# One schedule for attention and experts, with the tiles of rows picked while the counts still grow

## The chip, the core and the metric

The kernel runs on one core of a Trainium2 chip. The time is the device time of one launch in microseconds. The core has a matrix engine (TensorE, "PE" in the profile, its weight loads "PEld"), VectorE ("DVE"), ScalarE ("ACT"), GpSimd ("POOL") and SyncE ("SP", which here only issues transfers). They run side by side and meet through semaphores. Each executes its own list of instructions in order.

## The reference, cut to what matters

`x` is 32 blocks of 128 tokens of width 256 (4096 tokens), `ctx` the same shape. There are 16 heads of width 16, and 8 experts with a hidden width of 1024.

```python
xn = layernorm(x)
scores = einsum('bthd,bshd->bhts', xn * scale, ctx * scale)
x  = x + softmax(scores) @ ctx @ w_proj.T + b_proj           # attention, per block
xf = layernorm(x).reshape(4096, 256)
expert_idx = argmax(xf @ Wr.T + br, -1)                      # one expert for each token
h   = relu(einsum('td,efd->etf', xf, W1) + b1[:, None, :])
y   = einsum('etf,edf->etd', h, W2) + b2[:, None, :]
out = x + y[expert_idx, arange(4096)]                        # all in float32
```

## The kernel before, in words

The kernel has two programs, one after the other, each with a block of instructions for each engine.

**Attention (L252 to L646).** The work is a pipeline over 32 blocks of tokens. In "step" s each engine does one stage of several blocks: `s.has(lag)` asks whether block s - lag exists. Steps run from -7 to 36; steps 8 to 23 are a hardware loop of four steps a round (`walk`), so semaphore values and addresses come from registers there, and the others are written out. For one block the stages are: load x (lag -7), statistics on DVE (-6), the root on POOL (-5), the normalised q on ACT (-4), its transposition on PE (-3), first scores on PE (-2, the second `pairings` call, L457), their row maximum on DVE (`smax`, L519), the maxima turned (L437) and added to q (L583), scores again with the maximum subtracted (lag 0, L428), the exponential on ACT (L372), the product with V (lag 1, L416), turned back (L445), divided by the sums (L600), turned once more into `o_t`, the projection (lag 2, L421 and L423), residual and statistics (L532), the second layernorm, the router's logits (lag 3, L473), the argmax (lag 4), the rank of each token within its expert (L466, L467), and (lag 5) a scatter by GpSimd of the row to `routed` in HBM (L331), a region of rows for each expert. Both kinds of scores use the same four PSUM banks, `scores`: the first scores must have been reduced before the second kind overwrite them, and those must have been read by the exponential before the next first scores. In the steps before 32, SP also loads one chunk of 512 KB of the experts' weights a step (L281), until all of W1 and W2 lie in SBUF (`w_sb`).

**Between.** After the last block the tokens of each expert are counted (L478). DVE works out tables (L625 to L646): which expert each of 39 tiles of 128 rows belongs to, and at which row it begins. Pad rows are written behind each expert's region (L250). 39 tiles suffice for any counts (32 + 8 - 1).

**Experts (L666 to L829).** A second pipeline over the 39 tiles, steps -3 to 40, with steps 4 to 35 a loop. Stages: load the tile's rows (L684), layernorm again (L794, L799, L801, POOL's root L696, L816), the tile's W1 copied by DVE from `w_sb` to `w_now` (L782), transposition (L738), its copy by ACT `t_nt` (L714), first layer (L763, 16 matmuls for 8 chunks of the hidden width, to the four banks `scores` in two halves), relu by ACT (L723, 8 of them), second layer (L753, 8 matmuls), residual (L823) and the scatter of the result (L699). PE's order in a step is: turn the next tile, second layer of the tile before, first layer of this one. On PE the expert's number is read into a register before the second layer's waits.

Of the kernel before, what the change touches and what calls it, by code (L numbers as in the profile page):

```python
# [50 lines left out]
for _name, _n in (("ident", P), ("before", P), ("region", E), ("taken_first", E), ("count_back", E), ("expert", E),  # L51
                  ("full_rows", TOK // P), ("tile", TILES), ("tile_row", TILES), ("lane", 1), ("power", 1), ("round", 1),
                  ("part0", 1), ("part1", 1), ("part2", 1)):
    CONST_COLS[_name] = (CONST_WIDTH, CONST_WIDTH + _n)
    CONST_WIDTH += _n


RING = (("q", -3), ("n", 3), ("o", 1))
UNROLL = 4
FIRST_A, LAST_A = -7, NB + 4  # L60
LOOP_A = (2, 6)
FIRST_F, LAST_F = -3, TILES + 1
LOOP_F = (1, 9)


def uses_before(step):
    return sum(1 for s in range(FIRST_A, step) for _, lag in RING if 0 <= s - lag < NB)


STEADY = uses_before(UNROLL * LOOP_A[0]) - len(RING) * UNROLL * LOOP_A[0]  # L70


class Step:


    def __init__(self, round_, place, count):
        self.round, self.place, self.count = round_, place, count
        self.fixed = isinstance(round_, int)
        self.number = UNROLL * round_ + place

    def has(self, lag, least=0):

        return not self.fixed or least <= self.number - lag < self.count
# [4 lines left out]
    def side(self, lag, n=2):  # L88

        return (self.place - lag) % n  # L90

    def turn(self, lag, n=2):

        return UNROLL // n * self.round + (self.place - lag) // n

    def ring(self, name, back=0):

        at = [n for n, _ in RING].index(name)
        if not self.fixed:
            return self.number * len(RING) + (STEADY - back * len(RING) + at)  # L100
        s = self.number - back
        return uses_before(s) + sum(1 for _, lag in RING[:at] if 0 <= s - lag < NB)

    def bank(self, name):
        if self.fixed:
            return self.ring(name) % 2
        return (self.place * len(RING) + STEADY + [n for n, _ in RING].index(name)) % 2


def walk(engine, first, last, loop, count, body):  # L110

    for s in range(first, UNROLL * loop[0]):
        body(Step(s // UNROLL, s % UNROLL, count))
    with engine.Fori(loop[0], loop[1]) as round_:
        for place in range(UNROLL):
            body(Step(round_, place, count))
    for s in range(UNROLL * loop[1], last + 1):
        body(Step(s // UNROLL, s % UNROLL, count))
# [20 lines left out]
def build(nc, x, ctx_rows, ctx_heads, w_proj_t, b_proj, wr_t, b_r, experts, b1_cols, b2, consts, out):  # L139
# [4 lines left out]
    with ExitStack() as ctx:  # L144
        def sb(name, shape, dt, where=None):
            return (where or ctx).enter_context(nc.sbuf_tensor(name, shape, dt))
# [4 lines left out]
        def sems(name):  # L151
            return [sem(f"{name}{i}") for i in range(2)]


        psum_s = ctx.enter_context(nc.psum_tensor("scores", [P, H, P], F32))
        psum_r = [ctx.enter_context(nc.psum_tensor(f"transfer{i}", [P, 512], F32)) for i in range(2)]
        psum_m = [ctx.enter_context(nc.psum_tensor(f"sums{i}", [P, 512], F32)) for i in range(2)]
# [4 lines left out]
        def const(name):  # L162
# [5 lines left out]
        ones_bf = sb("ones_bf", [P, P], BF16)  # L168
        b_proj_parts = sb("b_proj_parts", [P, D], BF16)
        w_proj_sb = sb("w_proj_sb", [P, KC, D], F32)  # L170
        wr_sb = sb("wr_sb", [P, KC, E], F32)
        b1_sb = sb("b1_sb", [P, E, FC], F32)
        w_sb = sb("w_sb", [P, 4 * E, F], F32)


        taken = sb("taken", [P, E], BF16)
        pad = sb("pad", [P, ROW], F32)
# [4 lines left out]
        cst_in = sem("cst_in")  # L182
        consts_in = sem("consts_in")
        consts_set = sem("consts_set")
        experts_in = sem("experts_in")
        spare_written = sem("spare_written")
        counted, plan, pads_placed, pads_out, tables = (
            sem("counted"), sem("plan"), sem("pads_placed"), sem("pads_out"), sem("tables"))
        x_in, k_in, row_out = ([sem(f"{n}{i}") for i in range(4)] for n in ("x_in", "k_in", "row_out"))
        v_in, xr_in = sems("v_in"), sems("xr_in")  # L190
        stats1, root1, shift1, norm1 = sem("stats1"), sem("root1"), sem("shift1"), sem("norm1")
        scores_done, row_max = sem("scores_done"), sem("row_max")
        max_turned, max_added = sem("max_turned"), sem("max_added")
        shifted_done, exp_done = sem("shifted_done"), sem("exp_done")
        ring_full, ring_read = sem("ring_full"), sem("ring_read")
        pv_done, pv_read, back_done = sem("pv_done"), sem("pv_read"), sem("back_done")
        recip_done, o_done = sem("recip_done"), sem("o_done")
        proj_done, x2_done = sem("proj_done"), sem("x2_done")
        stats2, root2, shift2, norm2 = sem("stats2"), sem("root2"), sem("shift2"), sem("norm2")
        logits_done, logits_read = sem("logits_done"), sem("logits_read")  # L200
        choice, hot_done = sem("choice"), sem("hot_done")
        rank_done, taken_done, place, place_done = sem("rank_done"), sem("taken_done"), sem("place"), sem("place_done")
        number_set = sem("number_set")

        CHAIN = 3
        CONSTS_IN = 16 * 5
        CONSTS_SET = 9
        NUMBERS = 9
        SMALL = 384
        QUAD = 4  # L210

        a = ExitStack()
        with a:
            b_proj_sb = sb("b_proj_sb", [P, D], F32, a)
            b_r_sb = sb("b_r_sb", [P, E], F32, a)
            x_sb = [sb(f"x_sb{i}", [P, D], F32, a) for i in range(4)]
            q_pad = [sb(f"q_pad{i}", [P, PER, GROUPS, ROWS], F32, a) for i in range(2)]
            q_t = [sb(f"q_t{i}", [P, PER, P], F32, a) for i in range(4)]
            k_t = [sb(f"k_t{i}", [P, PER, P], F32, a) for i in range(4)]
            smax = sb("smax", [P, GROUPS, ROWS], F32, a)  # L220
            p_t = sb("p_t", [P, H, P], F32, a)
            v_one = [sb(f"v_one{i}", [P, H, DH + 1], F32, a) for i in range(2)]
            xr_sb = [sb(f"xr_sb{i}", [P, D], F32, a) for i in range(2)]
            pv_t = sb("pv_t", [P, H // QUAD, P], F32, a)
            o_sb = sb("o_sb", [P, H, DH], F32, a)
            o_t = sb("o_t", [P, KC, P], F32, a)
            row = [sb(f"row{i}", [P, ROW], F32, a) for i in range(4)]
            x2n = sb("x2n", [P, D], F32, a)
            x2n_t = sb("x2n_t", [P, KC, P], F32, a)
            st1, st2 = sb("st1", [P, 6], F32, a), sb("st2", [P, 6], F32, a)  # L230
            mv1, mv2 = ([sb(f"mv{n}{i}", [P, 2], F32, a) for i in range(2)] for n in (1, 2))
            ve1, ve2 = ([sb(f"ve{n}{i}", [P, 1], F32, a) for i in range(2)] for n in (1, 2))
            rs1, rs2 = ([sb(f"rs{n}{i}", [P, 1], F32, a) for i in range(2)] for n in (1, 2))
            nm1, nm2 = ([sb(f"nm{n}{i}", [P, 1], F32, a) for i in range(2)] for n in (1, 2))
            recip = sb("recip", [P, H], F32, a)
            logits = sb("logits", [P, E], F32, a)
            top = sb("top", [P, E], F32, a)
            top_at = sb("top_at", [P, E], U32, a)
            top_f = sb("top_f", [P, 1], F32, a)
            hot = [sb(f"hot{i}", [P, E], BF16, a) for i in range(2)]  # L240
            spot_x = sb("spot_x", [P, E], F32, a)
            spot_f = sb("spot_f", [P, 1], F32, a)
            spot_i = [sb(f"spot_i{i}", [P, 1], U32, a) for i in range(4)]

            def pad_experts(queue, which):

                queue.wait_ge(pads_placed, 1)
                for e in which:
                    first = queue.value_load(pad_row[0:1, e:e + 1], min_val=0, max_val=SPARE)  # L249
                    queue.dma_start(routed[bass.ds(first, P), :], pad[:, :]).then_inc(pads_out, 16)  # L250

            block = a.enter_context(nc.Block())  # L252

            @block.sync
            def _(sp):
                def step(s):
                    if s.has(-1):
                        sp.wait_ge(scores_done, s.item(-1) + 1)
                    if s.has(-7):
                        p = s.side(-7, 4)  # L260
                        if s.fixed and s.has(-7, 4):
                            sp.wait_ge(norm1, s.item(-7) - 3)
                        sp.dma_start(x_sb[p][:, :], x_rows[bass.ds(s.item(-7) * P, P), :]).then_inc(x_in[p], 16)
                        if s.fixed and s.item(-7) == 0:
                            sp.dma_start(cst[:, :], consts).then_inc(cst_in, 16)
# [215 lines left out]
            def _(dve):  # L481
# [29 lines left out]
                def step(s):  # L511
                    if s.fixed and s.number == -5:
                        prepare()
# [379 lines left out]
```

## Time and profile before

| | us |
|---|---|
| median of 3 runs | 579.71 (578.97 to 580.81) |
| the profiled execution, its own time | 581.87 |
| its span, first to last instruction | 579.9 |
| PE busy | 508.8 |
| DVE busy | 317.0 |
| ACT busy | 249.4 |
| POOL busy | 157.4 |

A profile holds one execution. "Busy" is the time in which an engine executes, "idle before" the gap ahead of an instruction with what ended it. Matmul records overlap their neighbours somewhat, since their ends are modelled. An fp32 matmul shows as two records.

### The profile page before, as it was taken

What the parts mean: (1) busy time and instruction counts of PE and PEld (TensorE: products, weight loads), DVE (VectorE), ACT (ScalarE), POOL (GpSimd) and SP (SyncE); (2) the same over time, 40 slices, a digit from 0 to 9 for tenths busy, and PEclk for the clock granted to TensorE, in tenths of its full rate; (3) what the DMA queues carried; (4) which work ended last, traced back from release to release, by engine and by line L of the source; (5) the groups of instructions that cost most, each with busy time, mean ns of one, the idle gap of its engine ahead of it and who ended that gap; (6) DMA issues with size and microseconds to landing.
All of it is one profiled execution on the core that took longest, in us unless ns stands there. A gap on an engine that the chain in (4) does not pass through costs nothing.

```text
span 579.9 us, 16873 instructions
## 1 busy us (share of the span) xinstructions
PE 508.8 (88%) x5791; PEld 451.5 (78%) x5792; DVE 317.0 (55%) x1096; ACT 249.4 (43%) x576; POOL 157.4 (27%) x284
## 2 busy tenths in 40 slices
PE   1689988888888899874299999999999999999995
PEld 0567777777777777753289999999999999999994
DVE  5567777777777777734454444444444444444420
ACT  2346666666666666531033333333333333333331
POOL 3111333333333332223012222222222222222211
PEclk9799999999999999975599999999999999999999
DMA  3456655565665655511501111111111111111000
GB/s 108 128 167 169 187 184 185 183 183 183 183 183 180 187 169 167 167 49 47 190 21 38 37 38 37 34 37 35 37 35 37 36 37 37 31 37 34 28 5 0
DMA packets 34661, 55.56 MB, mean 96 GB/s; under 512 B 5309, under 2 KB 24256, under 8 KB 34496
## 3 DMA queue, kind: packets, MB, share of 16 engines
q1 hardware_dynamic: 29664, 45.41, 26.4%
q0 software_dynamic: 3408, 8.66, 3.9%
q10 hardware_dynamic: 1552, 1.00, 0.7%
q8 instruction: 24, 0.39, 0.3%
q14 instruction: 13, 0.11, 0.1%
HBM read 45.14 MB, written 10.82 MB: 96 GB/s over the span
## 4 chain that ended last, share of the span: by engine, by line
PE 79%; ACT 10%; DVE 3%; DMA 3%; issue 2%; ACTq 1%; POOL 1%; SPq 0%; POOLq 0%; DVEq 0%
PE scores L763 24%; PE sums L753 23%; PE scores L402 13%; ACT p_t L372 10%; PE sums L416 5%; PE sums L423 5%; PE sums L473 3%; PE transfer L394 2%; PE transfer L738 2%; DVE smax L519 1%; PE sums L421 1%; DMA routed<-row,spot_i 1%; DMA b_sb<-in_b_cols 1%; ACTq L249 0%; DMA routed<-pad 0%
## 5 line engine op out<-in xcount | busy, mean ns | idle before, releaser
L723 ACT ACTIVATE hid<-scores,b_now 128x128 f32<-128x128 f32 x312 | 88.8, 368 | 178.7 <-PE scores L763 178.7
L763 PEld LDWEIGHTS scores<-t_nt,w_now 128*128 128x128 f32 x1248 | 147.2, 194 | 2.8 <-ACT t_nt L714 0.9
L763 PE MATMUL scores<-t_nt,w_now 128*128 128x128 f32 x1248 | 147.6, 277 | 0.5 <-ACT t_nt L714 0.5
L753 PE MATMUL sums<-w_sb,hid 128*128 x624 | 141.2, 379 | 0.7 <-ACT hid L723 0.7
L753 PEld LDWEIGHTS sums<-w_sb,hid 128*128 128x128 f32 x624 | 115.5, 190 | 15.0 <-issue 0.9
L782 DVE COPY w_now<-w_sb 128x2048 f32 x39 | 47.9, 1228 | 98.0 <-PE scores L763 94.3
L519 DVE TENSOR_REDUCE smax<-scores 128x16 f32<-128x2048 f32 x32 | 73.3, 2292 | 41.0 <-PE scores L402 41.0
L372 ACT ACTIVATE p_t<-scores 128x2048 f32<-128x2048 f32 x32 | 60.1, 1877 | 55.1 <-PE scores L402 55.1
L696 POOL TENSOR_TENSOR rs<-ve,cst 128x1 f32<-128x1 f32 x39 | 22.0, 564 | 208.9 <-DVE ve L801 208.9
L402 PE MATMUL scores<-k_t,q_t 32*128 32x128 f32 x1024 | 39.4, 292 | 23.2 <-ACT p_t L372 23.2
L402 PEld LDWEIGHTS scores<-k_t,q_t 32*128 32x128 f32 x1024 | 33.4, 194 | 30.7 <-issue 17.1
L699 POOL DMA_INDIRECT out<-t_out,t_id x39 | 43.0, 1104 | 26.6 <-DVE t_id L824 19.7
L328 POOL TENSOR_TENSOR rs<-ve,cst 128x1 f32<-128x1 f32 x32 | 18.1, 565 | 112.9 <-DVE spot_i L551 67.8
L331 POOL DMA_INDIRECT routed<-row,spot_i x32 | 34.0, 1061 | 42.1 <-DVE spot_i L551 36.9
L402 PEld LDWEIGHTS scores<-q_t,k_t 32*128 32x128 f32 x1024 | 32.3, 190 | 13.7 <-issue 11.6
L402 PE MATMUL scores<-q_t,k_t 32*128 32x128 f32 x1024 | 38.5, 288 | 3.1 <-DVE smax L519 3.1
L823 DVE TENSOR_TENSOR t_out<-sums,t_res 128x256 f32<-128x256 f32 x39 | 16.6, 425 | 39.4 <-PE sums L753 39.4
L416 PE MATMUL sums<-p_t,v_one 128*17 128x128 f32 x1024 | 35.9, 283 | 0.0
L423 PE MATMUL sums<-w_proj_sb,o_t 128*128 128x256 f32 x128 | 34.7, 396 | 0.0
L394 PE MATMUL transfer<-cst,q_pad 128*128 128x128 f32 x128 | 22.7, 304 | 12.6 <-DVE b_proj_parts L509 11.5
L809 DVE TENSOR_TENSOR t_res<-t_in,b_sb 128x256 f32<-128x256 f32 x39 | 16.6, 427 | 24.2 <-issue 24.2
L394 PEld LDWEIGHTS transfer<-cst,q_pad 128*128 128x128 f32 x128 | 14.6, 150 | 16.5 <-issue 11.6
(103 smaller groups left out, 618.2 us busy)
## 6 DMA issues: line engine op xcount, KB each, us to landing
w_sb<-in_experts SPq DMA_DIRECT2D x32, 512.0 KB, 4.5
k_t<-in_ctx_heads SPq DMA_DIRECT2D x32, 256.0 KB, 2.9
t_in<-routed SPq DMA_DIRECT2D x39, 136.0 KB, 2.2
v_one<-in_ctx_rows SPq DMA_DIRECT2D x32, 136.0 KB, 2.9
x_sb<-in_x SPq DMA_DIRECT2D x32, 128.0 KB, 2.1
xr_sb<-in_x SPq DMA_DIRECT2D x32, 128.0 KB, 3.3
b_sb<-in_b SPq DMA_DIRECT2D x1, 1024.0 KB, 5.2
routed<-pad SPq DMA_DIRECT2D x5, 136.0 KB, 2.2
```

Source lines behind the costliest of these rows:

```text
L331: pool.indirect_dma_start(out=routed, out_offset=bass.IndirectOffsetOnAxis(ap=spot_i[r][:, 0:1], axis=0), in_=row[r][:, :], in_offset=None ...
L372: act.activation(p_t[:, :, :], psum_s[:, :, :], ACT.Exp, scale=SCALE).then_inc(exp_done, 1)
L394: last = pe.transpose(psum_r[s.bank(name)][:, P * c:P * c + P], part, ident)
L402: last = pe.matmul(psum_s[:, PER * j + g, :], left[rows, g, :], right[rows, g, :], start=True, stop=True)
L416: last = pe.matmul(psum_m[0][32 * j:32 * j + DH + 1, P * g:P * g + P], v_one[s.side(1)][:, h, :], p_t[:, h, :], start=True, stop=True)
L423: last = pe.matmul(psum_m[1][:, 0:D], o_t[:, c, :], w_proj_sb[:, c, :], start=False, stop=(c == KC - 1))
L519: dve.tensor_reduce(smax[:, :, DH:DH + PER], psum_s[:, :, :].rearrange("p (j g) s -> p j g s", j=GROUPS), AX.X, ALU.max).then_inc(row_max, 1)
L699: pool.indirect_dma_start(out=out_rows, out_offset=bass.IndirectOffsetOnAxis(ap=t_id[p][:, 0:1], axis=0), in_=t_out[p][:, :], in_offset=No ...
L723: act.activation(hid[p][:, c, :], psum_s[:, FC * p + c, :], ACT.Relu, bias=b1_now[p][:, c:c + 1]).then_inc(hid_read, 1)
L753: last = pe.matmul(psum_m[p][:, 0:D], hid[p][:, c, :], w2, start=(c == 0), stop=(c == FC - 1))
L763: last = pe.matmul(psum_s[:, FC * p + c, :], w_now[p][:, k, P * c:P * c + P], t_nt[p][:, k, :], start=(k == 0), stop=(k == KC - 1))
L782: dve.tensor_copy(w_now[q][:, :, :], w_sb[:, bass.ds(4 * e, 2), :]).then_inc(w1_set, 1)
```

## The change

The two programs become one. All steps, -7 to 57, are written out; there is no hardware loop. Tile i of the experts runs in step 16 + i, beside the blocks of attention that are left, and alone from step 37 on. `s.has_tile(lag)` asks whether tile s - 16 - lag exists.

```diff
-LOOP_A = (2, 6)
-FIRST_F, LAST_F = -3, TILES + 1
-LOOP_F = (1, 9)
+LEAD = 16
+PICK_AHEAD = 3
+FULL_TILES = TILES - 2 * E + 2
+AFTER_A = NB + 1
+FIRST, LAST = -7, max(LEAD + TILES + 2, NB + 5)
...
-        psum_r = [ctx.enter_context(nc.psum_tensor(f"transfer{i}", [P, 512], F32)) for i in range(2)]
-        psum_m = [ctx.enter_context(nc.psum_tensor(f"sums{i}", [P, 512], F32)) for i in range(2)]
+        bank_s = ctx.enter_context(nc.psum_tensor("scores", [P, H, P], F32))
+        bank_h = ctx.enter_context(nc.psum_tensor("hidden", [P, 4, P], F32))
+        bank_v = ctx.enter_context(nc.psum_tensor("weighed", [P, 512], F32))
+        bank_m = ctx.enter_context(nc.psum_tensor("mixed", [P, 512], F32))
+        bank_y = ctx.enter_context(nc.psum_tensor("second", [P, 512], F32))
```

DVE no longer builds the tables. In each step from 13 on it picks one tile: it takes the expert with the most rows not yet given out, on one partition, ten small operations woven between the others (`given` holds what was given; `counts` is the rank matmul's first row, or the final counts from step 37 on):

```diff
+    dve.tensor_tensor(avail[0:1, :], counts, given[0:1, :], ALU.subtract)
+    dve.max(most[0:1, :], avail[0:1, :])
+    dve.max_index(most_at[0:1, :], most[0:1, :], avail[0:1, :])
+    dve.tensor_copy(most_f[0:1, :], most_at[0:1, 0:1])
+    dve.tensor_scalar(chosen[0:1, :], const("expert")[0:1, :], most_f[0:1, 0:1], None, ALU.is_equal)
+    dve.tensor_tensor_reduce(given_x[0:1, :], chosen[0:1, :], given[0:1, :], 1.0, 0.0, ALU.mult, ALU.add, first_f[0:1, :])
...
+    dve.scalar_tensor_tensor(out=given[0:1, :], in0=chosen[0:1, :], scalar=float(P), in1=given[0:1, :],
+                             op0=ALU.mult, op1=ALU.add)
...
+    dve.tensor_copy(tile_row[0:1, i:i + 1], first_f[0:1, :]).then_inc(picked, 1)
```

SP loads the tile's rows when the scatters of the blocks so far have landed, and its W1 (1 MB) from HBM into one of three buffers, two steps ahead. W2 stays in SBUF, loaded in steps 0 to 15. Only the tiles from the 26th on (`FULL_TILES`) wait for the pad rows. The copy `w_now` by DVE is gone:

```diff
+                if s.has_tile(-2):
+                    i = s.tile(-2)
+                    sp.wait_ge(picked, 2 * (i + 1))
+                    for r in range(4):
+                        seen = rounds(min(s.item(7), NB - 1) - r, 4) + 1
+                        sp.wait_ge(row_out[r], 16 * seen)
+                    if i >= 4:
+                        sp.wait_ge(y_read, 2 * (i - 3))
+                    if i >= FULL_TILES:
+                        sp.wait_ge(pads_out, 16 * E)
+                        sp.wait_ge(spare_written, 16)
+                    first = sp.value_load(tile_row[0:1, i:i + 1], min_val=0, max_val=SPARE)
+                    sp.dma_start(t_in[i % 4][:, :], routed[bass.ds(first, P), :]).then_inc(t_loaded[i % 4], 16)
... (the loads of x, k_t, v_one, xr and W2, as before)
+                if s.has_tile(-2):
+                    i = s.tile(-2)
+                    if i >= 3:
+                        sp.wait_ge(hid_done, 2 * (i - 2))
+                    e = sp.value_load(tile_expert[0:1, i:i + 1], min_val=0, max_val=E - 1)
+                    sp.dma_start(w1_now[i % 3][:, :, :].rearrange("p k f -> p (k f)"),
+                                 w1_rows[bass.ds(e, 1)].rearrange("a p f -> (a p) f")).then_inc(w1_in[i % 3], 16)
-                dve.tensor_copy(w_now[q][:, :, :], w_sb[:, bass.ds(4 * e, 2), :]).then_inc(w1_set, 1)
```

The layernorm's factor and shift of each row are kept in two spare columns of the row that is scattered, so a tile needs no statistics of its own; one DVE operation normalises it. POOL's root of a tile is gone too:

```diff
-                        dve.bn_stats(st[:, :], t_in[p4][:, 0:D]).then_inc(t_ln, 1)
-                        dve.bn_aggr(mv[:, :], st[:, :]).then_inc(t_ln, 1)
-                        dve.tensor_scalar(ve[:, :], mv[:, 1:2], EPS, None, ALU.add).then_inc(t_ln, 1)
-                        pool.tensor_tensor(rs[:, :], ve[:, :], const("power"), ALU.pow).then_inc(t_root, 1)
+                    dve.tensor_scalar(t_n[t % 2][:, :], src[:, 0:D], src[:, D + 1:D + 2], src[:, D + 2:D + 3], ALU.mult, ALU.add).then_inc(t_ln, 1)
```

PE's order in a step of the new kernel, with its waits, in short form (`first_layer` and `second_layer` are the matmuls of before, four chunks a call; `turn` is a row of transpositions):

```
has(1):       wait exp_done(s-1), v_in;  if s > 16: wait o_read(s-2), max_added(s)     -> product with V
has_tile(1):  wait y_read (tile before); if s <= 33: wait t_turned_read (this step's tile)
              e = pe.value_load(tile_expert[...]);  wait hid_read                     -> second_layer(i, 0, e)
has(0):       wait max_added(s), row_max(s+1)                                         -> pairings (second scores)
has(2):       wait o_read(s-2), logits_read(s-4)                                      -> projection
has(1):       wait pv_read                                                            -> turned back
has_tile(0):  wait t_turned_read, w1_in, hid_read                                     -> first_layer(i, 0, bank_h)
has(-3):      wait norm1, x2_done(s-2)                                                -> q turned
has_tile(1):                                                                          -> second_layer(i, 1)
has(-1):      wait row_max, o_done (before step 16: o_read)                           -> maxima turned
has(3):       wait norm2, q_read                                                      -> x2n turned
has(-2):      wait exp_done(s), q_read, k_in                                          -> pairings (first scores)
has_tile(0):  wait hid_read                  -> first_layer(i, 1, bank_h; bank_s from step 32 on)
has(1):       wait o_done, max_added(s+1)                                             -> o turned
has(4), (3):  wait hot_done, n_read                                                   -> rank, logits
has_tile(-1): wait t_ln                                                               -> next tile turned
```

ACT's order in a step: `pv_t`, `q_pad`, `x2n`, exponential, relu of the first half, `q_t`, `x2n_t`, relu of the second half, `o_t`, `t_nt`. On DVE the row maximum (`smax`) moves from the start of a step to its end, and the argmax chain now stands ahead of the residual of L532.

## Rows read from the trace of the kernel before

**Rows 1.** The page: busy time of PE, and its granted clock in 40 slices.
```profile
PE 508.8 (88%) x5791; PEld 451.5 (78%) x5792; DVE 317.0 (55%) x1096; ACT 249.4 (43%) x576; POOL 157.4 (27%) x284
PEclk9799999999999999975599999999999999999999
```

**Rows 2.** Stretches: window, busy time (instructions) per engine, PEclk, DMA share, GB/s.
```profile
60.00:224.00 164.00, 146.34 (x2679) 121.94 (x2673) 124.71 (x475) 103.22 (x156) 63.87 (x134) 1.00 0.59 181
...
138.22:253.30 115.08, 101.04 (x1841) 83.67 (x1841) 83.06 (x316) 70.08 (x105) 40.73 (x84) 1.00 0.56 172
253.30:273.20 19.90, 13.38 (x79) 10.01 (x79) 6.90 (x55) 4.26 (x9) 7.00 (x13) 0.50 0.08 29
286.70:290.80 4.10, 4.07 (x20) 4.07 (x21) 1.57 (x4) 0.00 (x0) 0.31 (x1) 0.52 0.26 92
290.80:573.00 282.20, 280.85 (x1931) 263.92 (x1929) 120.19 (x378) 99.21 (x350) 62.96 (x75) 1.00 0.11 33
```

**Rows 3.** Waits of PE: total us, times, longest.
```profile
PE scores L402 <- ACT p_t L372: 23.2, 30, 1.1
```

**Rows 4.** The chain that ended last: start us, us, what.
```profile
93.94 1.00 PE sums L416 x32
...
138.22 1.00 PE sums L416 x32
...
231.25 1.17 PE scores L402 x32
...
238.46 1.17 PE scores L402 x32
```

**Rows 5.** Timeline of one attention step: start us, us, engine, line, operation [idle before].
```profile
198.31 1.03 PE L423 MATMUL sums<-w_proj_sb,o_t 128*128 128x256 f32 x4
...
199.27 1.17 PE L402 MATMUL scores<-q_t,k_t 32*128 32x128 f32 x32
199.38 0.42 DVE L532 TENSOR_TENSOR row<-sums,xr_sb 128x256 f32<-128x256 f32 x1 [0.28 <-PE sums L423]
...
200.07 0.16 DVE L553 MAX8 top<-logits 128x8 f32<-128x8 f32 x1
...
200.38 0.66 PE L394 MATMUL transfer<-cst,q_pad 128*128 128x128 f32 x4
...
200.51 1.88 ACT L372 ACTIVATE p_t<-scores 128x2048 f32<-128x2048 f32 x1 [1.59 <-PE scores L402]
...
200.98 0.60 PE L445 MATMUL sums<-cst,pv_t 128*128 128x128 f32 x4
...
202.44 1.17 PE L402 MATMUL scores<-k_t,q_t 32*128 32x128 f32 x32 [0.65 <-ACT p_t L372]
...
203.68 2.29 DVE L519 TENSOR_REDUCE smax<-scores 128x16 f32<-128x2048 f32 x1 [1.15 <-PE scores L402]
...
204.40 1.07 PE L416 MATMUL sums<-p_t,v_one 128*17 128x128 f32 x32
```

**Rows 6.** Timeline of one tile step.
```profile
442.70 3.73 PE L763 MATMUL scores<-t_nt,w_now 128*128 128x128 f32 x32
...
446.47 1.14 ACT L723 ACTIVATE hid<-scores,b_now 128x128 f32<-128x128 f32 x4 [0.65 <-PE scores L763]
446.49 3.62 PE L753 MATMUL sums<-w_sb,hid 128*128 x16
...
447.49 0.40 ACT L714 ACTIVATE t_nt<-transfer 128x256 f32<-128x256 f32 x1
```

**Rows 7.** Waits around L809, DVE: cause, total us, times.
```profile
  issue: 24.2, 38
```

**Rows 8.** Timeline at the end of the span.
```profile
572.88 0.42 DVE L823 TENSOR_TENSOR t_out<-sums,t_res 128x256 f32<-128x256 f32 x1 [6.54 <-PE sums L753]
```

**Rows 9.** The page's transfers: target, source, queue, count, size, us from issue to landing.
```profile
w_sb<-in_experts SPq DMA_DIRECT2D x32, 512.0 KB, 4.5
...
b_sb<-in_b SPq DMA_DIRECT2D x1, 1024.0 KB, 5.2
```

More of the change, by code:

```diff
@@ L92, in turn @@
[L92 to L107, printed above, removed]
@@ L110, in walk, with has_tile, tile @@
[L110 to L118, printed above, removed]
+    def has_tile(self, lag, least=0):
+        return least <= self.number - LEAD - lag < TILES
+    def tile(self, lag):
+        return self.number - LEAD - lag
@@ new lines, in build @@
+        k_t = [sb(f"k_t{i}", [P, PER, P], F32) for i in range(4)]
+        smax = sb("smax", [P, GROUPS, ROWS], F32)
+        p_t = sb("p_t", [P, H, P], F32)
+        v_one = [sb(f"v_one{i}", [P, H, DH + 1], F32) for i in range(2)]
+        xr_sb = [sb(f"xr_sb{i}", [P, D], F32) for i in range(2)]
+        pv_t = sb("pv_t", [P, H // 4, P], F32)
+        o_sb = sb("o_sb", [P, H, DH], F32)
+        o_t = sb("o_t", [P, KC, P], F32)
+        row = [sb(f"row{i}", [P, ROW], F32) for i in range(4)]
+        x2n = sb("x2n", [P, D], F32)
@@ L468, in step @@
-                    if s.has(3):
-                        pe.wait_ge(ring_read, s.ring("n") + 1)
-                        if s.has(3, 1) and not s.has(1):
-                            pe.wait_ge(logits_read, s.item(3))
-                        for c in range(KC):
-                            last = pe.matmul(small[:, E:2 * E], x2n_t[:, c, :], wr_sb[:, c, :], start=(c == 0), stop=(c == KC - 1))
-                        last.then_inc(logits_done, 1)
-                walk(pe, FIRST_A, LAST_A, LOOP_A, NB, step)
@@ new lines, in step @@
+                if s.has(3):
+                    pe.wait_ge(n_read, s.item(3) + 1)
+                    if s.has(-3):
+                        pe.wait_ge(q_read, s.item(-3) + 1)
+                    for c in range(KC):
+                        last = pe.matmul(small[:, E:2 * E], x2n_t[:, c, :], wr_sb[:, c, :], start=(c == 0), stop=(c == KC - 1))
+                    last.then_inc(logits_done, 1)
+                if s.item(4) == NB:
+                    pe.wait_ge(taken_done, NB)
+                    pe.matmul(small[:, 0:E], ones_bf[:, :], taken[:, :], start=True, stop=True).then_inc(counted, 1)
@@ new lines, in step @@
+                if s.has_tile(-1):
+                    i = s.tile(-1)
+                    pe.wait_ge(t_ln, i + 1)
+                    if s.turn_in_y_bank():
+                        if i == 0:
+                            pe.wait_ge(n_read, s.item(4) + 1)
+                        if i >= 2:
+                            pe.wait_ge(y_read, 2 * (i - 1))
+                        bank, first = bank_y, D
+                    else:
+                        bank, first = bank_v, 0
+                    turn(bank, first, [t_n[i % 2][:, P * c:P * c + P] for c in range(KC)]).then_inc(t_turned, 1)
@@ L832, in constants @@
+            for n in range(FIRST, LAST + 1):
+                step(Step(n))
 def constants():
```

1162 lines of the change are left out of this document (570 added, 592 removed).

## The prediction, made before the changed kernel ran

> **What bounds the kernel now.** I read the page first. PE is busy 508.8 of 579.9 us and no other engine more than 55% [rows 1], so the question is where PE is idle or slow. The clock row answers half of it: it dips in two of 40 slices, in the middle of the span [rows 1]. I then cut the span into stretches [rows 2]. There the reader is to see three stages with different limits. From 290.8 to 573 PE is busy all the time at the full clock: the tiles are bound by PE. From 60 to 224 it is busy 146.3 of 164 us (89%): attention is nearly bound by it. From 253.3 to 290.8 the granted clock is 0.50 to 0.52, the lower level (1.2 GHz). The last attention work ends at 273.2, the first tile's matmul starts at 286.7, and between them PE has nothing: counts, tables, pad rows and first loads are one chain. Third, the waits: inside attention PE mostly waits for the exponential, 23.2 us in 30 waits [rows 3]. Last, the chain and one step in time order [rows 4, 5] give a period of (138.22 - 93.94)/6 = 7.38 us inside the loop, and 238.46 - 231.25 = 7.21 in steps written out.
>
> So of PE's 71 idle us, 14 lie at the start, some 25 between the programs, some 0.7 a step in attention, and 7 at the end.
>
> **The sum.** I split the new span at the start of step 16 (the product with V of block 15), which in the trace of before is 138.22 [rows 4].
>
> *Up to step 16.* Mostly attention alone, in another order. Four things meet the four banks of scores in a ring: the first scores (1.17 us), the maximum (2.29), the second scores (1.17), the exponential (1.88) [rows 5]. Their sum is 6.5; with four hand-overs of about 0.07 (the maximum starts at 203.68, 0.07 after the scores of 202.44 end) it is 6.8, a floor. Before, PE puts o turned, rank, logits, product with V and projection between first and second scores (from 203.61 - 7.21 = 196.40, the end of the first scores one period earlier, to 199.27: 2.9 us), which covers the maximum, and too little under the exponential, hence the idle 0.65. After, the projection moves behind the second scores. Between first and second scores stand now 2.9 - 1.08 = 1.8 us of work under 2.29 + 0.14 = 2.43 of maximum, an idle 0.6. Under the exponential stand projection 1.08, turned back 0.45, q turned 0.52, maxima 0.2, x2n turned 0.3, that is 2.6 us over 2.0: no wait for it any more. The q turn now also waits for the residual (0.42 and two hand-overs behind the projection, with the turn back of 0.45 as cover): 0.1. The step becomes 1.1 + 2.43 + 1.1 + 2.6 + 0.1 = 7.3. Against 7.21 in five steps before the loop that is +0.5, against 7.38 in eight steps of the loop -0.6. In steps 13 to 15 the pick adds ten small operations at 0.07 to 0.16 (one such operation is in [rows 5]) to a DVE that this order leaves little slack, since its last item is now the row maximum: 0.5 a step, +1.5. Step 16 starts at 138.2 + 1.4 = 139.6, with 0.2 to 1.5 us a DVE-late step as bounds: 138 to 143.
>
> *PE's work from there.* It doesn't change in amount. Attention: 101.0 us to 253.3 at the full clock, then 13.4 at half clock, which are 6.7 at full [rows 2]: 107.7. Tiles: 280.9 + 4.1 x 0.52 = 283.0 [rows 2], or 7.25 each for 39. Together 390.7. PE always has the other program's matmuls, so no half clock after the start. In the drain of attention (steps 32 to 36) each stage waits a step for the next, and a step has at least 7.25 us of tile work, which covers the root on POOL, the second layernorm and the argmax; before, they stood bare.
>
> *What PE still waits for in steps 16 to 32.* Count from the end of a step's second half of the first layer. ACT does four relus (0.12 + 1.14 [rows 6]), then `o_t` (0.38, like `t_nt`'s 0.40 [rows 6]): 1.65 with the overlap of neighbours. PE has o turned 0.28, rank and logits 0.6, tile turned 0.35: 1.2. Then the product with V waits for `o_t`: 0.5 idle. Behind that wait on PE stands all of the step, and ACT's `pv_t` waits for it. `t_nt` follows at 2.05, while PE does the product (1.0): hidden. Then the expert's number is read into a register, behind two waits. PE's own trace shows no such gap in the tile stage, where 3.7 us of matmuls are queued ahead of it; DVE, which has nothing queued, shows 24.2/38 = 0.64 us in front of L809 [rows 7]. Bounds 0 and 0.64; the product with V is 64 short instructions in 1.07 us, a thin cover, and I take 0.3. Everything else is early by more than a microsecond when I lay the step out: the row maximum ends 0.5 after the count starts and is needed at 4.9; exponential at 8.0, needed at 12.3; residual at 7.7, needed at 9.4. DVE has about 5.5 + 1.3 + 1.5 us of 14.6 and ACT 4.7 + 3.0. So a step is 6.5 + 7.25 + 0.8 = 14.6 us, 16 of them lose 12.8. Bounds: 0 (all hidden) and 1.8 (both in full, and one hand-over more late), 0 and 29 us.
>
> The Trainium skill (TensorE: Matmul & The Clock Gate, architectural detail on queue depths) gives TensorE a queue of 64 instructions, so that its sequencer can run ahead. By it the register read is hidden behind the product with V too and the sum falls by 16 x 0.3 = 5 us; the full PE of the tile stage [rows 2] agrees, the mixed step no row shows, and I keep the 0.3.
>
> *Tile steps alone, 33 to 54.* Order and margins: relu of the second half, then `t_nt`, is 0.12 + 1.14 + 0.4 + two hand-overs = 1.8, against PE's turn (0.3) and half a second layer (3.62/2 [rows 6]) = 2.1: hidden, by 0.3 us. If that cover is missed it costs up to 0.3 x 22 = 7. The copy `w_now` was off the path. The pads (four stores each on ACT and SP in step 37) stand in front of ACT's relu with about 4 us of PE work as cover, and the rows that need them are loaded from step 39: nothing.
>
> *W1 from HBM.* A tile step moves 1024 + 136 + 128 KB, 1.32 MB in 7.25 us: 182 GB/s. Attention moved 181 GB/s with the DMA engines 0.59 busy [rows 2], and 1 MB landed in 5.2 us, 512 KB in 4.5 beside other traffic [rows 9]. W1 is asked for some 16 us before use. Hidden.
>
> *The end.* Last second layer to end of span, as before: 579.9 - 572.9 = 7.0 [rows 8].
>
> Sum: 139.6 + 390.7 + 12.8 + 7.0 = 550.1 for the span. The profiled execution took 581.87 with a span of 579.9, and the median of the runs shown is 579.71, 0.2 below that span; so the median after is put at 550. The gain of 30, seen from the other side: of the 434.7 us from 138.2 to the last matmul, 14.0 + 13.2 + 13.5 + 2.0 + 1.3 = 44.0 are idle or lost to half clock (the five stretches from 138.22 to 573 [rows 2]); all of it goes, and 12.8 + 1.4 come back.
>
> **Rivals.**
>
> A, as summed: 550, own range 542 to 558. Chance 0.55.
>
> B, the mixed steps pack fully: ACT ends `o_t` in time and the register read is hidden. For it: PE shows no idle in 282 us of tiles. Against: `o_t` stands behind four relus. 550 - 13 = 537. Chance 0.17.
>
> C, the mixed steps are bound by hand-overs, not PE: single banks for hidden, product, projection and second layer, each freed by one engine that works in order. For it: in attention PE already waits in almost every step. Against: the margins above. At 1.8 us a mixed step and 0.3 us a tile step: 550 + 16 + 7 = 573. Chance 0.2.
>
> D, the other side: W1's stream becomes the bound in steps 33 to 54. If 1 MB beside rows and scatters costs twice the 4.5 us of the 512 KB [rows 9], and the transfers of one queue don't overlap, a step lasts 9.0 instead of 7.25: 22 x 1.75 = 38 us, 588. It decides from 8.6 us a step (30/22 over 7.25), that is when the queue gives less than 1.32/8.6 = 153 GB/s. Against it: 181 GB/s at 0.59 busy. Chance 0.05.
>
> E, the change doesn't do what it says: tiles are picked, but a wait on scatters or pads stops the pipe around steps 16 or 37 to 39, and 10 us of the bare chain return: 560, within my range. Chance 0.03.
>
> **Numbers.** The time is A's, 550. The range goes from B's edge into C's: 537 to 572; outside are the better half of B, the worse part of C, and D, some 0.2. About 0.3% (1.7 us) is what a measurement here tells from no change. Faster by more than that: A, B, E and C but for its far tail: 0.92. Within: 0.02. Slower: D and that tail, 0.06.
>
> **What would show it.** A granted clock of 1.0 from about 40 us to the end. Tile matmuls starting near 150 us. Mixed steps of 14.6 us with PE's gap before the product with V, ended by ACT's `o_t`; a gap of 0 there speaks for B, several gaps a step for C. Tile steps of 7.25 with no gap; PE waiting for W1 is D. The attention steps before 13 at 7.3, with PE waiting for `smax` and no longer for `p_t`. Wrong would be a mixed step above 16 us, a tile step above 7.6, or a time above 572.

## The result, and where the time went

The changed kernel takes 565.65 us (565.45 to 566.38), the kernel before 579.34 beside it: a ratio of 0.976, interval 0.974 to 0.979. It is faster, by 13.7 us where 29.7 were forecast (579.71 - 550), and 565.65 lies inside the range of 537 to 572, in its upper part. The direction was right, the gain half as large. The profiled execution took 565.83, with a span of 564.0.

The page of the changed kernel, to be read against [rows 1] and [rows 9]: PE is busy 90%, the clock dips once and briefly, and W1's 39 loads of 1 MB land in 5.4 us.

```profile
PE 505.9 (90%) x5791; PEld 446.9 (79%) x5791; DVE 290.4 (51%) x1392; ACT 250.6 (44%) x576; POOL 130.5 (23%) x245
...
PEclk9999999999999999999999999998999999999998
...
w_now<-in_w_rows SPq DMA_DIRECT2D x39, 1024.0 KB, 5.4
```

Step 16 starts at 143.34 and the last second layer ends at 554.4. Three stretches between them, with the columns of [rows 2]:

```profile
143.34:385.50 242.16, 227.71 (x2729) 198.86 (x2728) 124.64 (x640) 114.98 (x261) 59.28 (x105) 1.00 0.44 141
385.50:392.00 6.50, 4.85 (x17) 3.88 (x18) 1.30 (x14) 1.22 (x4) 0.96 (x1) 0.74 0.60 202
392.00:554.40 162.40, 162.36 (x1124) 152.58 (x1122) 60.62 (x378) 57.34 (x200) 25.42 (x28) 1.00 0.48 163
```

The reader is to see three things. The tile stage is as full as before (162.36 of 162.40). The mixed stage is idle for 242.16 - 227.71 = 14.45 us. And in 6.5 us around one gap the clock is 0.74, a mean over full speed and the lower level of 1.2 GHz. The lower level lies wholly in busy time of PE. The gap, and the stretch at the lower level behind it:

```profile
387.15 3.04 PE L476 MATMUL second<-w_sb,hid 128*128 x8 [1.67 <-ACT t_nt L434]
...
387.94:391.35 3.41, 3.41 (x10) 2.57 (x9) 0.00 (x0) 0.00 (x0) 0.00 (x0) 0.50 0.58 231
```

PE's waits over the whole span (columns of [rows 3]) name nearly all of it. Of the 14.45 us, 11.7 are for `o_t`, 1.3 for `q_t` in step 16, and 0.7 are three gaps with no releaser:

```profile
PE scores L458 <- DVE smax L817: 13.0, 16, 2.5
PE weighed L490 <- ACT o_t L428: 11.7, 16, 0.8
...
PE mixed L450 <- ACT q_t L418: 3.7, 3, 1.7
PE mixed L450 <- DVE row L739: 2.4, 14, 0.2
...
PE second L476 <- ACT t_nt L434: 1.7, 1, 1.7
```

The long wait for the exponential of [rows 3] is gone, as laid out. In its place stand the row maximum (before step 16) and `o_t` (behind it). One mixed step in time order, columns of [rows 5]; the next product with V starts at 245.24, so the step lasts 14.79:

```profile
228.57 0.38 PE L450 MATMUL weighed<-cst,o_sb 128*128 128x128 f32 x2
...
228.77 1.14 ACT L389 ACTIVATE hid<-hidden,b_now 128x128 f32<-128x128 f32 x4 [2.70 <-PE hidden L466]
...
229.29 0.41 PE L450 MATMUL second<-cst,t_n 128*128 128x128 f32 x2
...
229.79 0.40 ACT L428 ACTIVATE o_t<-weighed 128x256 f32<-128x256 f32 x1
...
230.45 1.07 PE L490 MATMUL weighed<-p_t,v_one 128*17 128x128 f32 x32 [0.74 <-ACT o_t L428]
...
231.55 1.99 PE L476 MATMUL second<-w_sb,hid 128*128 x8
...
233.47 1.17 PE L458 MATMUL scores<-q_t,k_t 32*128 32x128 f32 x32
```

**The ledger.** Forecast and measured, in us, from the two profiled executions:

| term | forecast | measured | more |
|---|---|---|---|
| start of step 16 | 139.6 | 143.34 | 3.7 |
| PE's work from there, at full clock | 390.7 | 227.71 + (4.85 - 1.7) + 162.36 = 393.2 | 2.5 |
| PE idle from there | 12.8 | 14.45 + 1.65 + 0.04 = 16.1 | 3.3 |
| lost to the lower clock | 0 | 0.50 x 3.41 = 1.7 | 1.7 |
| last matmul to end of span | 7.0 | 564.0 - 554.4 = 9.6 | 2.6 |
| span to median | -0.2 | 565.65 - 564.0 = 1.65 | 1.8 |

The sum is 15.6, and the miss 565.65 - 550 = 15.65. Of the first term 1.1 is scatter between executions and not the kernel's: the first product with V starts at 30.40 in this profile, at 29.31 in that of the kernel before, and at 29.33 in a second profile of the changed kernel, whose step 16 starts at 142.25.

### The profile page after: what moved, and what is told of

It reads as the page before. It is cut to its first block, busy times and chain, and to the rows that moved or that the text cites. A ratio compares the mean times of both kernels' runs of the same rounds, so it can differ in the third digit from the quotient of the medians.

```text
span 564.0 us, 16280 instructions
## 1 busy us (share of the span) xinstructions
PE 505.9 (90%) x5791; PEld 446.9 (79%) x5791; DVE 290.4 (51%) x1392; ACT 250.6 (44%) x576; POOL 130.5 (23%) x245
## 4 chain that ended last, share of the span: by engine, by line
PE 80%; DVE 9%; ACT 6%; issue 3%; DMA 1%; ACTq 0%; POOL 0%; DVEq 0%; POOLq 0%
PE second L476 25%; PE hidden L466 18%; PE scores L458 13%; PE scores L466 7%; DVE smax L817 7%; PE mixed L518 5%; ACT hid L389 4%; PE mixed L450 3%; PE weighed L490 3%; PE weighed L450 2%; PE mixed L516 1%; DVE row L739 1%; DMA b_sb<-in_b_cols 1%; ACT o_t L428 1%; ACT p_t L408 1%
## 5 line engine op out<-in xcount | busy, mean ns | idle before, releaser
L476 PE MATMUL second<-w_sb,hid 128*128 x624 | 150.1, 384 | 3.0 <-ACT t_nt L434 1.7
L476 PEld LDWEIGHTS second<-w_sb,hid 128*128 128x128 f32 x624 | 113.1, 191 | 20.0 <-issue 7.6
L389 ACT ACTIVATE hid<-hidden,b_now 128x128 f32<-128x128 f32 x220 | 62.9, 369 | 127.8 <-PE hidden L466 124.3
L466 PE MATMUL hidden<-t_nt,w_now 128*128 128x128 f32 x880 | 108.6, 277 | 0.0
L466 PEld LDWEIGHTS hidden<-t_nt,w_now 128*128 128x128 f32 x880 | 104.2, 192 | 2.8
L389 ACT ACTIVATE hid<-scores,b_now 128x128 f32<-128x128 f32 x92 | 26.3, 368 | 48.6 <-PE scores L466 45.4
L490 PE MATMUL weighed<-p_t,v_one 128*17 128x128 f32 x1024 | 35.0, 278 | 11.7 <-ACT o_t L428 11.7
L466 PEld LDWEIGHTS scores<-t_nt,w_now 128*128 128x128 f32 x368 | 44.5, 192 | 1.0
L466 PE MATMUL scores<-t_nt,w_now 128*128 128x128 f32 x368 | 44.8, 275 | 0.0
L490 PEld LDWEIGHTS weighed<-p_t,v_one 128*17 128x17 f32 x1024 | 26.1, 98 | 16.3 <-issue 15.8
```

Source lines behind the costliest of these rows:

```text
L389: act.activation(hid[i % 2][:, n, :], src[:, c, :], ACT.Relu, bias=b1_now[i % 2][:, n:n + 1]).then_inc(hid_read, 1)
L466: last = pe.matmul(bank[:, c, :], w1_now[i % 3][:, k, f:f + P], t_nt[i % 2][:, k, :], start=(k == 0), stop=(k == KC - 1))
L476: last = pe.matmul(bank_y[:, 0:D], hid[i % 2][:, n, :], w2, start=(n == 0), stop=(n == FC - 1))
L490: last = pe.matmul(bank_v[32 * j:32 * j + DH + 1, P * g:P * g + P], v_one[b % 2][:, h, :], p_t[:, h, :], start=True, stop=True)
```

## The experiments

Theory 1 was that the miss is hand-overs (waits of one engine for another) and one cost that moved, each of which can be taken away by itself. Its rival was that two programs side by side slow each other, so that a wait taken away comes back elsewhere. Ratios are to the kernel before, run beside each.

### o_t before the relus

In ACT's step the relus of the second half go behind the two copies:

```diff
-                if s.has_tile(0):
-                    relu(s.tile(0), 1, bank_s if s.second_half_apart() else bank_h)
                 if s.has(1):
                     act.wait_ge(o_turned, s.item(1) + 1)
...
                 if s.has_tile(-1):
                     i = s.tile(-1)
                     act.wait_ge(t_turned, i + 1)
...
+                if s.has_tile(0):
+                    relu(s.tile(0), 1, bank_s if s.second_half_apart() else bank_h)
```

> The changed kernel, but ACT copies o_t and t_nt before the four relus of the second half instead of after them. Theory 1: in steps 17 to 32 PE's 0.74 us before the product with V is the wait for o_t, which stands behind 1.14 us of relus; nothing else is late. Then 16 x 0.74 = 12 us go, and with them the gap of 1.67 us ahead of the second layer in step 33 and the dip of the clock behind it, about 3 us: 551. Rival: the mixed step is long because two programs share PSUM, SBUF and transfers; another wait takes the place of this one: 562 to 565.

Measured: 555.53, ratio 0.961 (0.959 to 0.964), some 8.7 us less than the changed kernel at its ratio of 0.976. Two rows of this kernel's timeline (the product with V of the step before starts at 213.44, a period of 14.28):

```profile
227.72 1.07 PE L490 MATMUL weighed<-p_t,v_one 128*17 128x128 f32 x32
229.12 1.99 PE L476 MATMUL second<-w_sb,hid 128*128 x8 [0.33 <-ACT hid L389]
```

The 0.74 is gone and 0.33 has come up behind the product with V; 0.52 a step stay won. The releaser named, a relu, is the one that came last by the profile. The relus that this half of the layer needs were long done. What stands there is the register read. The kernel with all four edits, below, moves it, and its 0.33 is gone. The gap of step 33 is 1.34 instead of 1.67, and from 374 to 384 the granted clock stays 1.00. That the gap by itself brings the clock down is not shown: see the experiment on x2n's bank.

### The register read at the start of the step

```diff
+                if s.has_tile(1):
+                    pe.wait_ge(picked, 2 * (s.tile(1) + 1))
+                    e = pe.value_load(tile_expert[0:1, s.tile(1):s.tile(1) + 1], min_val=0, max_val=E - 1)
                 if s.has(1):
...
-                    e = pe.value_load(tile_expert[0:1, i:i + 1], min_val=0, max_val=E - 1)
                     second_layer(i, 0, e)
```

> The changed kernel, but PE reads the tile's expert into its register at the start of a step, before it waits for o_t, instead of between the product with V and the second layer. Theory 1: the first half of the second layer starts 1.92 us ahead of the next matmuls in a mixed step and 1.73 in a tile step, and a few steps show 0.20 to 0.25 of idle more, because the register read delays the first weight load: 16 x 0.2 = 3 us go, and some 0.6 of the gap in step 33: 3 to 5 us less than the changed kernel. Rival: the 0.2 belongs to the change from narrow to full matmuls and stays: no change.

Measured: 560.38, ratio 0.969 (0.963 to 0.974); the changed kernel once more on that chip 566.21, 0.978 (0.973 to 0.983). 5.8 us less at the centre, a little above the 3 to 5. By the two traces of that chip the way from the start of step 16 to the end of the last second layer is 5.0 shorter (406.24 after 411.26), and 1.7 of that is the stretch at the lower clock, which doesn't occur in this kernel's profile. The timeline of this kernel:

```profile
227.53 1.07 PE L493 MATMUL weighed<-p_t,v_one 128*17 128x128 f32 x32 [0.73 <-ACT o_t L428]
228.53 1.99 PE L476 MATMUL second<-w_sb,hid 128*128 x8
230.45 1.17 PE L458 MATMUL scores<-q_t,k_t 32*128 32x128 f32 x32
```

From the product with V to the second layer it is now 1.00 instead of 1.10. The second layer's 1.92 to the next matmuls stays, as the rival had it, so the read isn't its cause. That it belongs to the change from narrow to full matmuls fits the records, but no run isolates it. In step 33 the gap falls to 0.97. The read shows where a wait has only just been released: 0.10 beneath the wait for `o_t`, 0.33 once that wait is gone, and 0.7 in step 33, while the tile stage alone shows no gap (162.36 of 162.40). The Trainium skill (TensorE: Matmul & The Clock Gate, queue depths) gives TensorE a queue of 64 instructions; if its sequencer runs ahead as far, the read would be hidden. In the tile stage the trace agrees, in the mixed steps it doesn't.

### The first tile in step 28

```diff
-LEAD = 16
+LEAD = 28
```

> The changed kernel with the first tile in step 28 instead of 16; nothing else. Theory 1: a mixed step of 14.80 us is no shorter than an attention step (7.43) and a tile step (7.25) apart, 14.68, so mixing in itself gains nothing and the whole gain is the cover of the drain and the missing chain between the programs: 12 fewer mixed steps give -1.4, 564. Rival, the mixing itself is worth the idle that attention alone shows on PE (0.66 and 0.17 us a step): 12 x 0.83 = +10, 575.

Measured: 562.33, ratio 0.975 (0.972 to 0.978), the changed kernel 0.976: within what can be told apart. The rival's +10 is excluded. Mixing sixteen steps gained nothing over mixing four; the new waits ate all the idle of attention that it filled.

### The first tile in step 37

```diff
-LEAD = 16
+LEAD = 37
```

with the three waits at a first tile limited to 32 blocks, and one more wait on PE for the residual in steps 30 to 33, which the turn of x2n gave before.

> The changed kernel with the first tile in step 37, behind all attention (one wait of PE more, for the residual's read, in steps 30 to 33). No step is mixed; tiles are still picked in the steps and W1 is still streamed. Theory 1: against the first tile in step 28 the drain of attention stands bare again, as in the kernel before (13.2 us of idle and half clock in its last 20 us), less the mixed steps: 11 us more than there, 573. Rival: nearly all of the gain is the missing chain of counts, tables and first loads, 13.5 us before, and the bare drain costs little: 564.

Measured: 573.22, ratio 0.989 (0.984 to 0.994). That is 8.5 us more than with four mixed steps by the ratios and 10.9 by the medians, near the 11 of theory 1. Picking tiles in the steps and streaming W1, with nothing mixed, gives 0.989; covering the drain of attention (its last steps, in which ever fewer blocks are left) gives the rest, to 0.975. PE's waits in this kernel show the bare drain again, and a window of it the lower clock, which costs half of PE's busy 9.40 there:

```profile
PE hidden L466 <- issue: 2.5, 1, 2.5
PE hidden L450 <- DVE o_sb L778: 2.3, 2, 1.1
PE hidden L450 <- DVE q_t L807: 2.1, 2, 1.7
...
PE mixed L615 <- DVE taken L708: 1.5, 1, 1.5
PE mixed L604 <- DVE hot L731: 1.4, 1, 1.4
...
265.60:282.66 17.06, 9.40 (x46) 7.92 (x44) 10.25 (x88) 2.84 (x8) 5.04 (x7) 0.50 0.61 201
```

### The drain at the end

POOL ends its list with a drain. Its records last, in us:

| kernel | indirect transfers since the drain before | drain |
|---|---|---|
| before, between the programs | 32 | 2.69 |
| before, at the end | 39 | 3.24 |
| changed, at the end | 71 | 5.87 |

0.083 or 0.084 us each in all three.

```diff
+                if s.number == 46:
+                    pool.drain()
                 if s.has_tile(2):
```

> The changed kernel with one more drain of POOL in step 46, where POOL is idle for 6 us a step. Theory 1: the drain at the end takes 0.083 us for each indirect transfer since the last drain (3.24 us after 39 and 2.69 after 32 in the kernel before, 5.87 after 71 here), so that of the last takes 11 x 0.083 = 0.9 and 5 us go: 560.6. Rival: the last drain waits for the last transfer to land and the number before doesn't matter: 565.6, no change.

Measured: 561.29, ratio 0.972 (0.970 to 0.975). The last drain is 0.96 us, after 11 transfers. The one of step 46, after 60, is 6.18, where 0.083 each would give 5.0: in the middle of the stage a drain is dearer, and why is not shown. It lies in POOL's idle time, with PE full around it. In its profile the last second layer ends at 554.0 and the span at 558.8: 4.8 instead of 9.6, which is the forecast. The median gives 2.4 by the ratios, whose intervals leave up to 5. The cost is shown in the trace, its size in the time only roughly.

### x2n in the second layer's bank

In steps 15 and 16 x2n is turned in `bank_y`, with waits for the tile's turn there (`t_turned_read`, `n_read`).

```diff
-                    if s.number < LEAD - 1:
+                    if s.number <= LEAD:
                         bank = bank_y
```

> The changed kernel with x2n turned in the bank of the second layer also in steps 15 and 16, so that it doesn't wait for the copy of q_t. Theory 1: the waits of 0.67 and 1.33 us there go: -2. Rival: another hand-over in the same two steps takes their place: 0.

Measured: 561.68, ratio 0.969 (0.963 to 0.975), -4 us at the centre. In its trace the wait of 1.33 in step 16 is gone; in step 15 the turn of `o` now waits 1.10 for DVE's q_t instead (0.32 before). So one of the two waits came back in part elsewhere. From the start of step 15 to that of step 17 this kernel takes 19.63 instead of 21.23, so that 1.6 us are the edit's. Of the rest, 1.1 is the scatter at the start of the profile (29.30 against 30.40), and 1.7 is something else: in step 33 this kernel has the same gap of 1.67, yet no stretch at the lower clock behind it.

```profile
384.83 1.99 PE L476 MATMUL second<-w_sb,hid 128*128 x8 [1.67 <-ACT t_nt L434]
...
380.00:390.00 10.00, 8.33 (x61) 7.61 (x60) 3.53 (x31) 2.86 (x10) 2.60 (x4) 1.00 0.45 147
```

So the gap alone doesn't bring the clock down each time, and single executions differ by 1.7 us on that account.

### W1 twice

```diff
+                    if i >= 1:
+                        sp.wait_ge(more_in, 16 * i)
+                    sp.dma_start(w1_more[:, :, :].rearrange("p k f -> p (k f)"),
+                                 w1_rows[i % E]).then_inc(more_in, 16)
```

> The changed kernel, and behind each load of a tile's W1 another 1 MB of W1 into a buffer that nobody reads. Theory 1: the stream of W1 is hidden with room to spare. In the tile steps 182 to 208 GB/s keep the DMA engines 0.5 to 0.62 busy, so about 330 GB/s are to be had, and two times W1 needs 2.37 MB in 7.25 us, 327 GB/s: no change to +6 us. Rival D: the queue is near its bound already; a second 1 MB a step takes another 4 us or more beyond the step: +80 us.

Measured: 572.05, ratio 0.989 (0.982 to 0.995): 7.2 us above the changed kernel at the centre, just above the 0 to 6, with intervals that leave 2 to 12. From 400 to 550, with the columns of [rows 2], and the one long wait of PE in it:

```profile
400.00:550.00 150.00, 147.05 (x1007) 137.99 (x1006) 55.97 (x336) 51.28 (x181) 21.40 (x22) 0.99 0.84 302
...
PE second L483 <- DVE t_id L820: 2.6, 1, 2.6
```

302 GB/s at 0.84 busy, and PE still 98% busy. The wait of 2.6 is for DVE, which had itself waited 5.6 us for the load of a tile's rows: once, the fuller queue shows in that load. PE never waits for W1. A stretch at the lower clock follows. Rival D's +80 is out: W1's stream has nearly its own size in reserve, at a price of some 1%.

### The kernel before, written out

Both hardware loops of the kernel before replaced by written-out steps.

> The kernel before with both hardware loops written out; nothing else. Theory 1: an attention step in the loop takes 7.38 us and a written-out one 7.20, the tile step 7.25 in both: 16 x 0.18 = 2.9 us go from 579.3, 576.4. Rival: the 0.18 comes from something else in those steps and stays: 579.

Measured: 575.84, ratio 0.996 (0.994 to 0.998), 2.2 us of the 2.9 forecast. Its attention steps are 7.21 apart throughout, as in:

```profile
66.58 0.28 PE L416 MATMUL sums<-b_proj_parts,ones_bf 128*128 128x256 bf16 x1
73.79 0.28 PE L416 MATMUL sums<-b_proj_parts,ones_bf 128*128 128x256 bf16 x1
81.00 0.28 PE L416 MATMUL sums<-b_proj_parts,ones_bf 128*128 128x256 bf16 x1
```

Against that kernel the new order's 7.43 before step 16 is a loss of 0.22 a step, which the loop of the kernel before had hidden.

### All four edits, and when tiles begin

> The changed kernel with four edits: o_t and t_nt before the second half's relus, the register read at the start of PE's step, a drain of POOL in step 46, and the turn of x2n in the bank of the second layer also in steps 15 and 16 (its wait for q_t there was 0.67 and 1.33 us). Theory 1: -9 for the first as measured, -5 for the 0.33 us that the register read still shows in each mixed step once o_t is early, -2.6 to -4.9 for the drain, -2 for the bank: 545. Rival: hand-overs that were hidden come up in their place, and only the first and the drain count: 552.

Measured: 541.04, ratio 0.935 (0.930 to 0.940). The rival's 552 is excluded, and it is 4 below theory 1's 545. In the traces the way from step 16 to the end of the last second layer is 19.2 shorter (391.87 after 411.02), where the parts that lie in it sum to 16: together they are worth more than one by one. No wait of note comes back in the mixed stage:

```profile
140.00:375.00 235.00, 233.08 (x2780) 205.19 (x2777) 130.14 (x669) 117.72 (x269) 62.12 (x111) 1.00 0.48 154
```

99% busy, the second layer follows the product with V by 1.00, and the second layers of two steps are 13.88 apart:

```profile
222.12 1.07 PE L495 MATMUL weighed<-p_t,v_one 128*17 128x128 f32 x32
223.12 1.99 PE L478 MATMUL second<-w_sb,hid 128*128 x8
...
237.00 1.99 PE L478 MATMUL second<-w_sb,hid 128*128 x8
```

The same kernel with `LEAD = 28`:

> The kernel with the four edits (o_t early, register early, drain, bank) and the first tile in step 28 instead of 16. Theory 1: without the new waits a mixed step is 13.88 us, against 14.68 for an attention step and a tile step apart, so that mixing now is worth 0.8 a step: 12 x 0.8 = 9.6 us slower than with the first tile in step 16, 550. In the changed kernel the same edit took nothing away. Rival: when tiles begin doesn't matter here either: 541.

Measured: 552.21, ratio 0.954 (0.947 to 0.960), 11 us slower. Of that 1.0 is not the mixing's: with the tiles later, the last drain of POOL covers 23 transfers instead of 11 and takes 1.94 instead of 0.96. Over twelve steps the rest is 0.8 us a step, the idle of attention that was forecast. With the waits gone, mixing is worth that.

### The ring of attention

Up to step 15 ACT normalises x2n first in its step, and PE turns it under the row maximum:

```diff
                     last.then_inc(pv_done, 1)
+                if s.has(3) and s.number < LEAD:
+                    pe.wait_ge(norm2, s.item(3) + 1)
+                    turn(bank_y, 0, [x2n[:, P * c:P * c + P] for c in range(KC)]).then_inc(n_turned, 1)
```

> The kernel with the four edits, and up to step 15 x2n is normalised by ACT at the start of the step and turned by PE between the product with V and the second scores, where PE waits 0.66 us for the row maximum, instead of under the exponential, where PE has 0.6 us more work than the exponential lasts. Theory 1: the attention step is the ring of first scores, maximum, second scores and the longer of exponential and PE's work beneath it; 0.31 of that work moves under the maximum: 7.43 becomes 7.12, 13 steps give -4 us, 537. Rival: another wait (DVE's residual or the argmax chain ahead of it) sets the step: 541.

Measured: 539.49, ratio 0.931 (0.925 to 0.937), the fastest kernel of the study. PE's wait for the maximum falls to 0.21, the step to 7.21:

```profile
66.95 0.44 PE L457 MATMUL second<-cst,x2n 128*128 128x128 f32 x2
67.59 1.18 PE L465 MATMUL scores<-q_t,k_t 32*128 32x128 f32 x32 [0.21 <-DVE smax L833]
...
74.15 0.44 PE L457 MATMUL second<-cst,x2n 128*128 128x128 f32 x2
74.80 1.17 PE L465 MATMUL scores<-q_t,k_t 32*128 32x128 f32 x32 [0.21 <-DVE smax L833]
```

0.22 a step instead of 0.31: the first scores of the next block start 63.92 - 61.49 = 2.43 behind the end of the second scores instead of 65.62 - 62.98 = 2.64 in the changed kernel. The exponential isn't what they wait for yet: it ends at 63.50. What takes the missing 0.1 is not shown. Against the four edits alone the time moves by 0.4%, 2.3 us, where 4 were forecast. The intervals of the two ratios overlap, so that the shorter step is shown by the trace and the time is not. In step 15 this kernel's trace has a new wait of 1.50 for DVE's `q_t`, with a stretch at the lower clock behind it, which costs another 1.7.

## Why the prediction was right, and where it failed

**What bounds the kernel, and what goes.** Right. The 44.0 us of idle and half clock after 138.2 went. The tile stage has its 7.25 us a tile without a gap, the drain of attention is covered, and the kernels with the first tile in steps 28 and 37 show cover and chain as separate gains.

**W1 from HBM, the tile steps, the pads.** Right: no PE wait for W1, and twice the stream costs some 1%.

**The mixed step.** The step of the prediction that failed most, with 2.5 + 3.3 + 1.7 = 7.5 of the 15.7 us: the mixed step is 14.8 and not 14.6, and the steps at its edges are worse. Its mechanism was the right one, PE waiting for `o_t` behind four relus, and the sizes were off.

- The wait. I gave a hand-over 0.07 us. From ACT to PE it takes 0.26 (`o_t` ends at 230.19, PE starts at 230.45), so the wait is 0.74, not 0.5.
- The register read. I put it at 0.3, and it shows 0.10. The two errors cancel: 0.74 + 0.10 is the 0.8 a step that was forecast, by luck.
- The work. I added 6.5 and 7.25. A step's work is 14.79 - 0.74 - 0.10 = 13.95 instead of 13.75, and all the work behind step 16 is 2.5 above the forecast. Full matmuls next to narrow ones take longer in the records (1.92 against 1.73 for half a second layer, 1.89 against 1.78 for half a first); that this is the reason is not shown.
- The edges. I laid out one steady step and took it for all. Step 16 waits 1.33 for `q_t` in a bank that a tile has taken over. Step 33, the first without a product with V to cover `t_nt` and the register read, waits 1.67. These two are 3.0 of the 3.3 us of idle time that the forecast lacked. The clock came down behind the second, as in four of the five other profiles with that gap (1.67 to 1.76), and cost 1.7; "no half clock after the start" was wrong.

**Up to step 16.** The ring was right in kind, and the wait for the maximum 0.66 as against 0.6. The step is 7.43 instead of 7.3. I set it against 7.21 in the steps before the loop, but the kernel before does the first four of them in 28.2 us (products with V at 29.31 and 57.51), the changed one in 29.75: this alone is 1.2 of the 3.7. Steps 13 to 15, with the pick on DVE, cost 23.8 us for three instead of 23.4, and the 0.67 in step 15 for `q_t` was overlooked. The 1.1 by which the first product with V is late is scatter, as said above.

**The end.** "As before, 7.0" failed. The drain of POOL at the end grows with the indirect transfers since the last one: one drain of 5.87 where two had 2.69 and 3.24. The 2.69 in the middle was not removed, it moved to the end, where nothing covers it. With that the end is 9.6.

**The median.** The profiled execution of the kernel before was 2.2 us above the median of its runs, and I took its span as the median of the changed kernel. That put the forecast 1.8 too low before any mechanism came in.

**The rivals.** C's time, 573, is nearer to what was measured than A's 550, but its mechanism is not what the trace shows: it wanted 1.8 us of waits in a mixed step and 0.3 in a tile step, and there are 0.84 and none. B is what the four edits come near to (541 against its 537). D is refuted. E didn't happen: the waits of steps 15 and 16 are for a bank of PSUM, not for scatters or pads.

## What to carry to other kernels

When two pipelines are woven into one, write out the consumer's queue at every hand-over: an in-order engine that does 1.14 us of work nobody waits for ahead of a 0.4 us copy cost the bound engine more than half of what each mixed step could give (0.52 of the 0.92 us between 14.80 and 13.88). Lay out the steps at the seams (the first, the last, and each in which a cover disappears) as well as the steady one. Ask of each fixed cost between two programs whether it goes or only moves, and measure a forecast against the execution that it was summed from.

## What was not expected of the hardware

A drain of POOL at the end of a program takes 0.083 us for each indirect transfer of 128 rows since the drain before: 2.69, 3.24 and 5.87 after 32, 39 and 71 of them, and 0.96 and 1.94 after 11 and 23. In the middle of the tile stage it took more, 5.37 after 48 and 6.18 after 60.

A single gap of 1.67 us on PE, in a stage that is otherwise 94% busy, was followed by matmuls at the lower clock (half a second layer in 2.84 us instead of 1.73), and so was one of 1.50 in the last kernel. Sixteen gaps of 0.74 and single ones of 1.33 and 1.34 were not. Nor was the same gap of 1.67 in the kernel with x2n in the second layer's bank. The length of the gap alone doesn't tell what the clock will do.
